# Attention output y: turned by a DMA transpose instead of by TensorE, gamma and beta applied in place by ScalarE

## The diff under test

The 8 transposes of each tile on TensorE and the PSUM tile `psY` are gone. The sync engine now issues one DMA transpose of `yb` straight into `yT`, once `y_normed(c)` is signalled and the out-projection before has read `yT`. ScalarE then applies gamma and beta to `yT` in place. In the sync program `turn_y(c - 1)` stands near the head of iteration c, behind the transpose of k and ahead of everything else of that iteration; the last one, `turn_y(15)`, stands between the two last stores of `xr`. Waits on the bank of `psY` become waits on the transfer.

```diff
-    psY = PS("psY", 1024, BF16)
@@ sync engine
+    def turn_y(y, c):
+        y.wait_ge(*at("y_normed", c))
+        if c >= 1:
+            y.wait_ge(*at("wo", c - 1, 1))
+        landed(y.dma_start_transpose(out=by_block(yT[:]), in_=yb[:]), "y_turned", c)
@@ def attention_traffic(y):
         for c in range(NT):
             if c >= 2 and c % 2 == 0:
                 turn_k(y, c // 2)
+            if c >= 1:
+                turn_y(y, c - 1)
             if c + 4 < NT:
                 turn_x(y, c + 4)
@@
         for c in (NT - 2, NT - 1):
+            if c == NT - 1:
+                turn_y(y, c)
             y.wait_ge(*at("att_added", c))
             landed(y.dma_start(out=s_x2[rows(c), :], in_=xr[c % 2][:]), f"st_xr{c % 2}", c)
@@ gate_up1, TensorE
         if n == 2:
-            t.wait_ge(*at("y_bank_free", YUSE[("y", NT - 1)]))
+            t.wait_ge(*at("xT_ready1", 0))
@@ attention_tensor
-        def turn8(src, off, waits=()):
-            n = p["Y"]
-            if n >= 1:
-                t.wait_ge(*at("y_bank_free", n - 1))
-            for s in range(8):
-                m = t.transpose(psY[:, s * 128:(s + 1) * 128], src(s), ident[:])
-            done(m, "y_bank", n)
-            p["Y"] += 1
-        def y_turn(c):
-            t.wait_ge(*at("y_normed", c))
-            turn8(lambda s: yb[:, s * 128:(s + 1) * 128], 0)
@@
                 intra(c, 0)
-                if c >= 1:
-                    y_turn(c - 1)
                 scores(c, 1)
@@
-        t.wait_ge(*at("y_bank_free", YUSE[("y", NT - 2)]))
         x_turn1(t, 0)
         gate_up1(t, 0, 0)
         gate_up1(t, 0, 1)
-        t.wait_ge(*at("xT_ready1", 0))
-        y_turn(NT - 1)
         out_proj(NT - 1)
@@ y_out, ScalarE
-            s.wait_ge(*at("y_bank", u))
-            if c >= 1:
-                s.wait_ge(*at("wo", c - 1, 1))
+            s.wait_ge(*at("y_turned", c))
             for k in range(DK):
-                m = s.activation(yT[:, k * 128:(k + 1) * 128], psY[:, k * 128:(k + 1) * 128],
+                m = s.activation(yT[:, k * 128:(k + 1) * 128], yT[:, k * 128:(k + 1) * 128],
                                  AF.Identity, bias=gb[:, DK + k:DK + k + 1],
                                  scale=gb[:, k:k + 1])
@@ y_norm, ScalarE
-                s.wait_ge(*at("y_bank", YUSE[("y", c - 1)]))
+                s.wait_ge(*at("y_turned", c - 1))
```

More of the change, by code:

```diff
@@ L772, in attention_tensor @@
     def attention_tensor(t):
-        p = {"P": 0, "Y": 0}
-        def turn8(src, off, waits=()):
-            n = p["Y"]
-            if n >= 1:
-                t.wait_ge(*at("y_bank_free", n - 1))
-            for s in range(8):
-                m = t.transpose(psY[:, s * 128:(s + 1) * 128], src(s), ident[:])
-            done(m, "y_bank", n)
-            p["Y"] += 1
+        p = {"P": 0}
         def next_P():
@@ L978, in p_order @@
         return out + [("o", NT - 1, 0), ("o", NT - 1, 1)]
-    def y_order():
-        return [("y", c) for c in range(NT)]
     PUSE = {u: i for i, u in enumerate(p_order())}
-    YUSE = {u: i for i, u in enumerate(y_order())}
     TURN0 = {u: i for i, u in enumerate(turns0())}
@@ L1166, in y_out @@
         def y_out(c):
-            u = YUSE[("y", c)]
-            s.wait_ge(*at("y_bank", u))
-            if c >= 1:
-                s.wait_ge(*at("wo", c - 1, 1))
+            s.wait_ge(*at("y_turned", c))
             if c == 0:
@@ L1173, in y_out @@
             for k in range(DK):
-                m = s.activation(yT[:, k * 128:(k + 1) * 128], psY[:, k * 128:(k + 1) * 128],
+                m = s.activation(yT[:, k * 128:(k + 1) * 128], yT[:, k * 128:(k + 1) * 128],
                                  AF.Identity, bias=gb[:, DK + k:DK + k + 1],
                                  scale=gb[:, k:k + 1])
-            done(m, "y_bank_free", u)
-            S.same(("y_bank_free", u), ("yT_ready", c))
+            done(m, "yT_ready", c)
         def silu(n, g, u):
```

## What the kernel has to compute

```python
x = x + 0.5 * ffn(layernorm(x), w_gate, w_up, w_down)      # fp4 quantised
x = x + attn(layernorm(x), ...)
x = x + 0.5 * ffn(layernorm(x), w_gate, w_up, w_down)

# attn: 16 heads of 64, E = 1024
q = lrpe(x @ Wq);  k = lrpe(x @ Wk);  v = x @ Wv            # silu, then rotary
energy = tril(q @ k^T)                                      # no softmax
out = (energy @ v) * sigmoid(x @ Wg1 @ Wg2)
mu, var = mean(out), var(out)                               # over the 1024 features
y = (out - mu) * rsqrt(var + EPS) * gamma + beta
return y @ Wo
```

## The kernel as it stood

| what | value |
| --- | --- |
| time, median of 3 runs | 1442.34 us (1441.5 to 1442.52) |
| the profiled execution's own time | 1446.96 us |
| its span on the slowest core, 0 | 1445.4 us (all cores 1434.5 to 1445.4) |
| busy over the span | PE 90%, DVE 75%, ACT 48%, POOL 32% |
| attention, last projections and tails of it | about 650 to 992 us of the span |
| tiles 6 and 7 (770 to 811 us): PE busy, granted clock | 37.62 of 41 us, 0.96 |
| end of attention (946 to 991 us): PE busy, granted clock | 27.41 of 45 us, 0.77 |
| the same stretch: DMA share, GB/s | 0.68, 236 |

### Profiler output for the unedited kernel

How to read it: one execution, slowest core, us unless ns; L and a number is a source line. 1 busy time by engine, 2 the same in 40 slices (tenths; PEclk the granted TensorE clock), 3 DMA queues, 4 the chain that set the end, 5 groups by cost and what they waited for, 6 DMA issues and landing times.

```text
span 1445.4 us, 24615 instructions; the slowest of 8 cores (1434.5 to 1445.4 us)
## 1 busy us (share of the span) xinstructions
PE 1294.1 (90%) x8008; PEld 698.2 (48%) x8008; DVE 1082.0 (75%) x1466; ACT 686.7 (48%) x888; POOL 459.3 (32%) x425
## 2 busy tenths in 40 slices
PE   0369899999889999996999999959999999999998
PEld 0234344455555554464565666524444444444444
DVE  7887876898777998845776677756787778777775
ACT  5686567888844544424444544433332322232221
POOL 6856664666534666601222122110000000000000
PEclk9989999999999999998999999979999999999999
DMA  8769968988944799717545563285223322322222
GB/s 225 175 143 237 234 150 193 260 243 259 289 158 134 215 312 318 246 60 159 169 148 155 144 183 92 63 291 178 66 57 93 71 64 62 99 66 57 67 66 59
DMA packets 154429, 226.20 MB, mean 156 GB/s; under 512 B 102272, under 2 KB 105600, under 8 KB 150592
## 3 DMA queue, kind: packets, MB, share of 16 engines
q1 hardware_dynamic: 153568, 215.98, 50.4%
q0 software_dynamic: 736, 8.65, 5.4%
HBM read 143.86 MB, written 73.92 MB: 151 GB/s over the span
## 4 chain that ended last, share of the span: by engine, by line
PE 65%; DVE 15%; DMA 7%; issue 6%; ACT 4%; SPq 2%; POOL 1%; DVEq 1%; ACTq 0%; POOLq 0%
PE psg L721 10%; PE psu L721 10%; PE psd L737 10%; PE psd L677 7%; PE psg L652 6%; PE psP L803 5%; PE psu L652 5%; PE psP L903 3%; PE psP L815 3%; PE psT L624 2%; DMA s_h<-hc 2%; DMA hin<-s_h 2%; DVE wbm L1285 2%; DVE wq L1302 1%; DMA wl<-wdown 1%
## 5 line engine op out<-in xcount | busy, mean ns | idle before, releaser
L1679 POOL TENSOR_TENSOR wl<-wl,wiv 128x1024 f32<-128x1024 f32 (+1 forms) x68 | 174.3, 2563 | 106.7 <-DVE wiv L1290 106.7
L652 PE MATMUL psg<-Wcg,xqT 128*128 128x512 bf16 (+1 forms) x768 | 175.5, 373 | 3.5 <-ACT Wcu L1025 3.5
L652 PE MATMUL psu<-Wcu,xqT 128*128 128x512 bf16 (+1 forms) x768 | 169.4, 364 | 0.0
L721 PE MATMUL psg<-Wg,xqT 128*128 128x512 bf16 (+1 forms) x768 | 167.8, 362 | 1.5 <-ACT xqT L1107 1.5
L721 PE MATMUL psu<-Wu,xqT 128*128 128x512 bf16 (+1 forms) x768 | 167.8, 362 | 0.0
L677 PE MATMUL psd<-Wd,hqT 128*128 128x512 bf16 x704 | 156.7, 379 | 0.0
L737 PE MATMUL psd<-Wd,hqT 128*128 128x512 bf16 x660 | 144.9, 379 | 0.1
L1131 ACT ACTIVATE sg<-psg 128x512 f32<-128x512 f32 x96 | 53.5, 558 | 184.9 <-PE psg L721 175.5
L1716 POOL TENSOR_SCALAR rs<-mv 128x1 f32<-128x1 f32 x32 | 7.0, 218 | 389.5 <-DVE mv L1429 371.1
L624 PE MATMUL psT<-ident,wq 128*128 128x128 bf16 x528 | 45.2, 235 | 84.8 <-DVE wq L1302 58.6
L652 PEld LDWEIGHTS psu<-Wcu,xqT 128*128 128x128 bf16 x768 | 75.8, 99 | 79.7 <-issue 4.8
(11 more groups left out here) (133 smaller groups left out, 2395.9 us busy)
## 6 DMA issues: line engine op xcount, KB each, us to landing
hin<-s_h SPq DMA_DIRECT2D x16, 1408.0 KB, 10.4
s_h<-hc SPq DMA_DIRECT2D x80, 256.0 KB, 7.3
xin<-x SPq DMA_DIRECT2D x32, 512.0 KB, 11.1
wl<-wgate SPq DMA_DIRECT2D x22, 512.0 KB, 7.0
wl<-wup SPq DMA_DIRECT2D x22, 512.0 KB, 6.0
wl<-wdown SPq DMA_DIRECT2D x16, 512.0 KB, 5.1
s_x<-xin SPq DMA_DIRECT2D x16, 512.0 KB, 10.5
xl<-s_x SPq DMA_DIRECT2D x16, 512.0 KB, 4.8
```

Source lines behind the costliest of these rows:

```text
L652: m = t.matmul(ps[n % 3][:, 0:mw], xqT0[i][:, kk * 128:(kk + 1) * 128], Wc[w][c % 3][:, kk * mw:(kk + 1) * mw], start=(kk == 0), stop=(kk ...
L721: m = t.matmul(ps[n % 3][:, 0:mw], xT[:, kk * 128:(kk + 1) * 128], z["W" + w][:, DK * m0 + kk * mw:DK * m0 + (kk + 1) * mw], start=(kk == ...
L1679: done(g.tensor_tensor(wb(x), wb(x), over16(iv, nb), ALU.mult), name + "_scaled", *key)
```

## On the chip

Slower: a run takes 1.1% more time than it did.

The changed kernel took 1453.35 us (median of four, 1452.63 to 1473.46) against 1442.43 us before: 0.8% more by the medians. The ratio of the runs is 1.0106, with a 95% interval of 1.0062 to 1.015; one of the four runs, 1473.46 us, pulls it up (two of its cores had a granted clock of 0.955 and 0.950; without it the ratio of the means would be 1.0074). So it is slower, by 10.9 us by the medians. In some executions the cores of a die run at a lower granted clock and the kernel takes some per cent longer; the times given with the experiments are medians without those.

What follows compares the result with a forecast made beforehand. The prediction took TensorE to bound most of the middle of attention, in turns with VectorE. It summed -4 (saving) + 13 (tile 14) + 1 (last tile) + 2 (clock) = +12 us, to 1454 us, range 1446 to 1460.

Steps and rivals of the forecast that it cites:

- The saving in the middle of attention: Middle of attention: 8 transposes per tile leave TensorE, about 0.45 us gained in half of the tiles, some 4 us.
- the full 0.6 us a tile: Each tile: TensorE time of the removed transposes, at most 16 x 0.6 = 10 us, partly lost waiting for VectorE's mask.
- The 13 us at tile 14: End of attention: tile 14's transpose lands behind the Wu and Wd loads, so its output projection starts 13 us later.
- a store issued into the same stretch: End of attention: store of xr issued at 954.44 released the load behind it only at 975.36, taken as queueing behind weights.
- The way out that it named: Tile 14: transpose shares engines with the loads, lands within 5 us, only the saving is left: 1439 us; faster given 0.06.
- 1 us for the last tile: Last tile: a 5.1 us DMA transpose replaces 0.6 us on PE and some work that hid it, 1 us more.
- 2 us for a lowered clock: Last output projections: PE idles longer ahead of them, so 2 us more is allowed for the clock.
- a tile in the middle hides 5 us: Middle of attention: the output projection comes late enough in a tile to hide a DMA transpose landing in 5.1 us.
- the sum of 12 us: Whole kernel: -4 + 13 + 1 + 2 = +12 us, slower, with a chance of 0.87.
- the large term: End of attention: the 13 us by which tile 14's output projection starts later, behind the weight loads.

## Afterwards

### Why the prediction was right, and where its reasons were not

The outcome was right: 1454 us was forecast, with 1446 to 1460, and 1453.35 us was measured. The main cause is the one that was named. The DMA transpose of tile 14 goes out behind 7680 KB of weight loads (Wu and the first part of Wd) that are still in flight, and on the slowest core of the profiled run it landed 14.9 us after its issue, where the median is 2.8 us. With tile 14 alone turned on TensorE again the kernel took 1440.61 us, 2.6 us less than the kernel before measured beside it (1443.23 us); with tile 14 alone turned by DMA it took 1455.7 us, 12.5 us more. The steps, one by one:

- **The saving in the middle of attention, forecast at 4 us, was 5.4 us** on the slowest core between the output projections of tiles 0 and 13. The reason given for its not being the full 0.6 us a tile holds: from about 690 to 925 us TensorE's wait for VectorE's mask rose from 15.4 us to 18.3 us. A part of what the transposes gave up was waited away there.
- **The 13 us at tile 14 were 12.8 us, and the reason was right.** The prediction said that the transpose waits because it stands behind the loads on one queue; it read this from a store issued into the same stretch, which needed 21 us. In the changed kernel the first of the transpose's 256-byte packets moved 10.3 to 13.2 us after the issue, on every core, by when 237 to 251 of the loads' 256 packets had gone. With the loads issued behind the transpose, it landed after 2.8 to 5.1 us. (The kernel still took 1454.56 us so: a store behind the moved loads now held back the transpose of tile 15, for which TensorE waited 11.06 us.)
- **The way out that it named was no way out.** It said that the transpose might share the engines with the loads and land within 5 us. Issued from ScalarE's own queue it does share them, and it still landed after 13.2 to 17.4 us; the kernel took 1454.66 us, 11.4 us more than before. In 3 us its queue moved 77 packets and that of the loads 78; those of the loads held 16 KB and an engine for 0.6 us each. With the loads cut into 2 KB packets it was 448 to 452, and the landing came down to 12.2 to 12.8 us. The Trainium skill, page "DMA: Bandwidth & Descriptors", section "Queues, rings and completion order", says that each DMA engine goes round the queues that have work, a whole packet at a time; the counts of these two runs agree.
- **1 us for the last tile was not there.** Tile 15's transpose was issued when the loads were over. From the output projection of tile 14 to that of tile 15 it took 20.2 us, 0.3 us less than before.
- **2 us for a lowered clock had the wrong sign.** The output projection of tile 14 ran 0.4 us longer (5.99 us, 5.59 before), but that of tile 15 took 3.61 us in place of 5.30 us: the granted clock in it was 1.00 instead of 0.68, and 1.7 us came back. The idle time at tile 14 is not what did it. With tile 14 on TensorE again and no such idle time, tile 15 took 3.61 us on seven of the eight cores; with only tile 14 by DMA, and the idle time there, it took 5.30 us on six. In the kernel before it was 5.30 us on six cores and 3.61 us on two. So the fast projection mostly goes with tile 15's own transpose being off TensorE; why is not shown.
- **The start of attention was missed.** The first transpose of y landed after 6.4 us on the slowest core, ScalarE stood still for 4.5 us in front of gamma and beta, and TensorE for 4.0 us behind ScalarE. With tiles 0 and 14 on TensorE the kernel took 1436.4 us, 4.2 us less than with tile 14 alone. The forecast assumed that a tile in the middle hides 5 us, which is true of the middle only.

So the sum of 12 us came near the 10.9 us measured partly by luck: the large term was right, and of the small ones two errors cancel, the start of attention put at nothing (it cost 5.9 us on that core), and 3 us for the last tile and the clock that did not come (together -2.4 us there). It also hid that the change as such is worth having: 14 of the 16 tiles turned by DMA made the kernel 0.5% faster than before (ratio 0.993 to 0.9969), and the two that fall into busy or awkward moments of the transfers turn that into a loss.

What stays open is why the first transpose is late. Nothing else of size was in flight: the store of 1408 KB ahead of it was over by 672 us, after which no packet moved for 3 us, and from 677 to 679 us, in the midst of the transpose, this is all that core 0's engines did:

```profile
DMA packets 4, 0.02 MB, mean 9 GB/s; under 512 B 3, under 2 KB 3, under 8 KB 3
```

503 small packets moved before that pause and 479 in the 2 us after it. Tile 14's transpose on core 0 has such a pause too: about half of its packets moved in the microsecond from 967 us, the other half from 970 us on, so some 2 of its 14.9 us are not the loads. The run that gives tile 0 back shows what the lateness costs, not what makes the pause.

### What to carry to other kernels

A DMA transpose is not a transfer of 256 KB but a thousand small packets: price it by what else will be in flight when it is issued, tile by tile, and not by its median. Behind a large load on the same queue it waits until the load is out; on a queue of its own it takes turns with the load's packets, and with 1056 packets to move that was no faster (13.2 to 17.4 us against 13.0 to 15.9 us). Before a small transfer goes onto the critical path, look for the weight prefetch that overlaps it, and leave on the compute engine the few tiles where they meet. Moving the prefetch behind it helps only if nothing else in the same queue's program waits for a transfer that then lies behind the prefetch.

### What the runs showed that was not expected

- Two queues with work shared the engines packet for packet, 77 to 78 and 448 to 452, whatever the packets held (256 B or so against 16 KB or 2 KB). A queue of its own is no priority.
- The issue itself was long while the loads were in flight: the transpose of tile 14 kept the sync engine for 4.96 us and the store behind it for 4.97 us, where the median issue of the transpose is 1.27 us.
- ScalarE needs 3.18 us for gamma and beta from SBUF in place, and 2.90 us from PSUM: eight overlapping instructions of 479 ns against 468 ns by the medians, each started 385 ns after the one before instead of 342 ns.
- The loss at the start differs between the cores of one chip, 2.4 to 6.6 us in one execution, and the slowest core sets the time: six cores lost 3.6 to 6.3 us in all while the kernel lost 10.9.
